# A four-layer transformer on one core: normalisation moved from VectorE to ScalarE, router logits in the shared expert's product, key and query stores in halves, and a new order of all work

## The edit

- The normalised tokens: VectorE's subtract and multiply (64 operations) become one ScalarE activation each, with scale 1/std and bias -mean/std. VectorE negates the means (one small operation per batch), GpSimd multiplies them by 1/std.
- The negated maximum is split by a negating reduction and an addition; the sign of the low part is moved into the constant rows.
- Layer 1's router logits leave the v projection and take 16 unused columns between the shared expert's gate and up columns. ScalarE copies those rows out (one operation per batch), TensorE turns them back (four products per batch).
- In layer 1 a multiplication (flow) and the addition of mn_b move from VectorE to GpSimd, and the expert counts are reduced before they are added up. The shared expert's hidden rows get a second buffer.
- Each store of queries and keys is issued in two halves with a semaphore each, and the loads of heads wait only for their half.
- The order of all parts on each engine, and the choice of PSUM banks, are new; the two tables are left out below but for two lines.

```diff
...
@@ -69,14 +69,14 @@
     },
     "DVE": {
         "set_dve": [(0,)], "tern_scaled": keys(range(12)),
...
-    "turn": "3 72 138 204 372 436 448 470 578 594 620 642 660 715 826 939",
-    "expert_in": "499 500 506 504 513 518 527 521 531 536 542 540 556 558 560 564",
+    "turn": "1 52 144 207 375 432 444 469 582 598 623 646 664 711 829 952",
+    "expert_in": "500 501 507 504 520 519 529 524 540 538 544 542 562 561 569 563",
...
@@ -854,7 +860,7 @@
         pe.wait_ge(*s.loaded("front1"))
         xT = [m.turned(b)[:, kc, tt * P:(tt + 1) * P] for kc in range(KC)]
         products(to[:, 0, :], [(xT[kc], m.wqk1[:, kc, :]) for kc in range(KC)])
-        products(to[:, 1, 0:C + E1], [(xT[kc], m.wv1[:, kc, :]) for kc in range(KC)]).then_inc(*s.done("proj"))
+        products(to[:, 1, 0:C], [(xT[kc], m.wv1[:, kc, :]) for kc in range(KC)]).then_inc(*s.done("proj"))
 
...
@@ -916,6 +922,13 @@
             made = products(to[:, tt * E1:(tt + 1) * E1], [(m.earlier[:, :], m.r["load"][:, tt, :]), (m.ones16[:, :], m.carry[:, :])] + [(m.ones16[:, :], m.r["load"][:, t0, :]) for t0 in range(tt)])
         made.then_inc(*s.done("count"))
 
+    def logit_turn(b):
+        to = bank("logit_turn", b)
+        pe.wait_ge(*at("logit_rows", b))
+        for tt in range(TT):
+            made = mm(to[:, tt * 32:tt * 32 + 32], m.logit_rows[32:STACK, tt * P:(tt + 1) * P], m.ident[32:STACK, 32:STACK], start=True, stop=True)
+        made.then_inc(*s.done("logit_turn"))
+
     def expert_turn(e):
         to = bank("expert_turn", e)
...
@@ -1066,20 +1079,8 @@
         V.bn_aggr(m.moments[:, i, tt, :], m.stats[:, i, tt, :]).then_inc(*dve.up())
         dve.wait_ge(*s.last("stat", [(k, b, t2) for t2 in range(TT - 1)]))
         dve.wait_ge(*dve.own())
+        V.tensor_scalar(m.minus_mean[:, i, :], m.moments[:, i, :, 0], -1.0, None, ALU.mult).then_inc(*dve.up())
         V.tensor_scalar(m.rstd[:, i, :], m.moments[:, i, :, 1], EPS, None, ALU.add).then_inc(*s.done("stat"))
-
-    def norm(k, b, tt):
-        i = b % 2
-        dve.wait_ge(*at("root", k, b))
-        if b >= 2 or k > 0:
-            k2, b2 = (k, b - 2) if b >= 2 else (k - 1, b + 2)
-            dve.wait_ge(*at("turn", k2, b2))
-            if k2 == 1:
-                dve.wait_ge(*s.sent(b2))
-            if k2 == 3:
-                dve.wait_ge(*at("with_xn", b2))
-        V.tensor_scalar(m.normal(k, b)[:, tt, :], m.x[:, b * TT + tt, :], m.moments[:, i, tt, 0:1], m.rstd[:, i, tt:tt + 1],
-                        ALU.subtract, ALU.mult).then_inc(*s.done("norm"))
 
     def cut_low(k, b):
...
@@ -1154,9 +1157,9 @@
         cols = m.minus_max[k][g % 2][:, :].rearrange("p (h i n) -> p h i n", h=2, i=2)
         if 4 * b + g >= 2:
             dve.wait_ge(*s.max_kept(k, *((b, g - 2) if g >= 2 else (b - 1, g + 2))))
-        V.tensor_scalar(cols[:, :, 0], top_, -1.0, None, ALU.mult).then_inc(*dve.up())
-        dve.wait_ge(*dve.own())
-        V.scalar_tensor_tensor(cols[:, :, 1], top_, -1.0, cols[:, :, 0].bitcast(F32), ALU.mult, ALU.subtract).then_inc(*dve.up())
+        V.tensor_reduce(cols[:, :, 0], top_.unsqueeze(3), AX.X, ALU.max, negate=True).then_inc(*dve.up())
+        dve.wait_ge(*dve.own())
+        V.tensor_tensor(cols[:, :, 1], top_, cols[:, :, 0].bitcast(F32), ALU.add).then_inc(*dve.up())
         dve.wait_ge(*dve.own())
         V.transpose(m.max_rows[k][g % 2][:, :].bitcast(F32), m.minus_max[k][g % 2][:, :].bitcast(F32)).then_inc(*s.done("shift"))
 
...
@@ -1249,12 +1252,6 @@
         dve.wait_ge(*dve.own())
         V.reciprocal(keys_, keys_).then_inc(*s.done("norm_inv"))
 
-    def flow(b):
-        grouped = m.inflow[b % 2][:, :, :].rearrange("p t (h d) -> p (t h) d", d=D)
-        dve.wait_ge(*at("flow_kv", b))
-        dve.wait_ge(*at("norm_inv", b))
-        V.tensor_tensor(grouped, grouped, m.norms[b % 2][:, 1, :, :].rearrange("p t h -> p (t h)").unsqueeze(2).to_broadcast([P, TT * H, D]), ALU.mult).then_inc(*s.done("flow"))
-
     def admitted(b):
         to, gate_ = bank("inflow_turn", b), m.gates[b % 2][:, 0:KC, :]
         dve.wait_ge(*at("inflow_turn", b))
...
@@ -1305,12 +1302,6 @@
         V.reciprocal(small("var"), small("var")).then_inc(*dve.up())
         dve.wait_ge(*dve.own())
         V.tensor_tensor(grouped(m.normed), grouped(m.normed), small("var").unsqueeze(2).to_broadcast([P, 2 * H, D]), ALU.mult).then_inc(*s.done("scaled"))
-
-    def finish(b, half_):
-        part, grouped, small = group_views(b, half_)
-        normed = m.normed[b % 2][:, part, :]
-        dve.wait_ge(*at("weighted", b, half_))
-        V.tensor_tensor(normed, normed, m.mn_b[:, :].unsqueeze(1).to_broadcast([P, 2, C]), ALU.add).then_inc(*s.done("finish"))
 
     def gate_rows(b):
...
@@ -1391,9 +1382,10 @@
         to, r = bank("count", b), m.r
         hot, expert, position = r["onehot"][:, :, :, :], r["expert"][:, :, :], r["position"][:, :, :]
         dve.wait_ge(*at("count", b))
-        for tt in range(TT):
-            V.tensor_tensor(m.carry[:, :], m.carry[:, :], r["load"][:, tt, :], ALU.add).then_inc(*dve.up())
+        if b < BATCH - 1:
+            V.tensor_reduce(r["loads"][:, :], r["load"][:, :, :].rearrange("p t e -> p e t"), AX.X, ALU.add).then_inc(*dve.up())
             dve.wait_ge(*dve.own())
+            V.tensor_tensor(m.carry[:, :], m.carry[:, :], r["loads"][:, :], ALU.add).then_inc(*dve.up())
         V.tensor_tensor(r["prod"][:, :, :, :], hot, tiles(to[:, 0:TT * E1]).unsqueeze(2).to_broadcast([P, TT, 2, E1]), ALU.mult).then_inc(*dve.up())
         dve.wait_ge(*dve.own())
         V.tensor_reduce(position, r["prod"][:, :, :, :], AX.X, ALU.add).then_inc(*dve.up())
...
@@ -1568,6 +1560,18 @@
             act.wait_ge(*at("tern_out", j - 3))
         A.activation(t["mag"][:, :], m.tern_raw[j % 4][:, :], ACT.Abs).then_inc(*act.up())
         A.activation(t["sign"][:, :], m.tern_raw[j % 4][:, :], ACT.Sign).then_inc(*s.done("tern_cast"))
+
+    def norm(k, b, tt):
+        i = b % 2
+        act.wait_ge(*at("root", k, b))
+        if b >= 2 or k > 0:
+            k2, b2 = (k, b - 2) if b >= 2 else (k - 1, b + 2)
+            act.wait_ge(*at("turn", k2, b2))
+            if k2 == 1:
+                act.wait_ge(*s.sent(b2))
+            if k2 == 3:
+                act.wait_ge(*at("with_xn", b2))
+        A.activation(m.normal(k, b)[:, tt, :], m.x[:, b * TT + tt, :], ACT.Identity, bias=m.shift[:, i, tt:tt + 1], scale=m.rstd[:, i, tt:tt + 1]).then_inc(*s.done("norm"))
 
     def turned(k, b):
...
@@ -1727,10 +1731,7 @@
         if b >= 2:
             act.wait_ge(*s.last("centre", [(b - 2, h) for h in PAIRS]))
             act.wait_ge(*at("flow_kv", b - 2))
-        A.copy(m.qkv[b % 2][:, tt, :], to[:, :, :].rearrange("p a c -> p (a c)")[:, 0:3 * C]).then_inc(*act.up())
-        if b >= 2:
-            act.wait_ge(*at("route_c", b - 2))
-        A.copy(m.logits[b % 2][:, tt * E1:(tt + 1) * E1], to[:, 1, C:C + E1]).then_inc(*s.done("proj_out"))
+        A.copy(m.qkv[b % 2][:, tt, :], to[:, :, :].rearrange("p a c -> p (a c)")[:, 0:3 * C]).then_inc(*s.done("proj_out"))
 
     def convd(b, kc):
         c = m.conv[b % 2][:, kc, :]
...
@@ -1790,29 +1791,44 @@
     def shared_tanh(k, b, c):
         to, n_rows = bank("shared", k, b, c), (P, I - P)[c]
         act.wait_ge(*at("shared", k, b, c))
-        if b > 0:
-            act.wait_ge(*s.last("out", [(k, b - 1, i) for i in PAIRS]))
+        if k == 1 and b >= 2:
+            act.wait_ge(*s.last("out", [(1, b - 2, i) for i in PAIRS]))
         elif k == 1:
             fresh1(1)
             act.wait_ge(*s.last("low", [(0, BATCH - 1, j) for j in range(UNITS)]))
+            act.wait_ge(*at("mean", BATCH - 1))
             for g in (2, 3):
                 act.wait_ge(*s.max_kept(0, BATCH - 1, g))
+        elif b > 0:
+            act.wait_ge(*s.last("out", [(3, b - 1, i) for i in PAIRS]))
         else:
             act.wait_ge(*s.last("combine", [(b2, tt) for b2 in B for tt in range(TT)]))
-        if (b, c) == (0, 1):
+        if c == 1 and b < (2 if k == 1 else 1):
             act.wait_ge(*at("spare_clear", k))
-        h = m.shared_h[k][0:n_rows, c, :]
+        h = m.shared_h[k][b % 2][0:n_rows, c, :]
         if k == 1:
             A.activation(h, to[0:n_rows, 0, :], ACT.Silu).then_inc(*s.done("shared_tanh"))
         else:
             A.activation(h, to[0:n_rows, 0, :], ACT.Tanh, scale=0.5).then_inc(*s.done("shared_tanh"))
 
+    def logit_rows(b):
+        to = bank("shared", 1, b, 1)
+        act.wait_ge(*at("shared", 1, b, 1))
+        if b > 0:
+            act.wait_ge(*at("logit_turn", b - 1))
+        else:
+            act.wait_ge(*s.last("down", [(BATCH - 1, i) for i in PAIRS]))
+        A.copy(m.logit_rows[32:STACK, :], to[32:STACK, 0, :]).then_inc(*s.done("logit_rows"))
+
     def route_exp(b):
         r = m.r
-        act.wait_ge(*s.last("proj_out", [(b, tt) for tt in range(TT)]))
+        to = bank("logit_turn", b)[:, 0:TT * 32].rearrange("p (t e) -> p t e", e=32)[:, :, E1:2 * E1]
```

(163 more changed lines are left out.)

31 lines of the change are left out of this document (13 added, 18 removed), and 283 rows, old and new, of the table DUE.

## What the kernel has to compute

```python
def layer(x, attn, ffn):                 # four layers, x is (4, 512, 256) f32, 16 heads of 16
    xn = (x - mean(x)) / sqrt(var(x) + 1e-5)      # no weights; one for both branches
    return x + attn(xn) + ffn(xn)

def L0_attn(xn):   # L3_attn: rotary q and k instead of the alibi and the causal mask
    s = q @ k.T / sqrt(16) + slopes * (key_position - 511);  s = where(causal, s, -inf)
    return softmax(s) @ v @ Wo + bo
def L0_ffn(xn):    # ternary-quantised weights
    return rms_norm(silu(xn @ Wgate) * (xn @ Wup)) @ Wdown
def L1_attn(xn):   # no softmax: a gated scan along the tokens
    q, k = l2norm(xn @ Wq.T), l2norm(xn @ Wk.T);  v = xn @ Wv.T
    c = silu(conv4(xn));  ig, gamma, og = sigmoid of (c @ Wig.T, c @ Wg.T, c @ Wog.T) + biases
    mem[t] = gamma[t] * mem[t - 1] + ig[t] * k[t] * v[t]
    return group_norm(group_norm(mem, mn_w, mn_b) * q, gn_w, gn_b) * og @ Wo.T
def L1_ffn(xn):    # 16 experts of 176, top 2, at most 128 tokens each, and one shared expert
    scores = sqrt(softplus(xn @ gate_w.T));  idx = top_k(scores + gate_b, 2)
    return sum(w * expert[idx](xn)) + (silu(xn @ Ws1.T) * (xn @ Ws3.T)) @ Ws2.T
def L2_attn(xn):   # one head of 256;   L2_ffn: weights from spline control points
    return softmax(q @ k.T / 16) @ v @ wo.T
def L3_ffn(xn):    # 8 experts, top 2 by softmax(router), computed densely, and one shared
    return xn + (sigmoid(xn @ g.T) * (xn @ u.T)) @ d.T + sum(comb[e] * expert[e](xn))
```

## Baseline

| | |
|---|---|
| Time, median of 3 (lowest to highest) | 1252.56 us (1252.36 to 1254.79) |
| Profiled execution: its own time, its span | 1257.51 us, 1256.2 us |
| TensorE matmul busy | 1109.2 us, 88% of the span |
| VectorE busy | 896.4 us, 71% |
| ScalarE busy | 603.4 us, 48% |
| GpSimd busy | 483.6 us, 38% |
| Chain that ended last, by engine | PE 59%, DVE 24%, ACT 7%, issue 4%, DMA 3%, POOL 2% |
| Mean granted TensorE clock | 0.947 of full speed |

### Profiler output for the unedited kernel

The page is one execution under the profiler, slowest core; times in us unless marked ns, Lnnn a source line. Parts: engine busy times, 40 slices in busy tenths (PEclk is TensorE's granted clock), DMA queues, the critical chain, the costliest instruction groups (busy, mean ns, idle before and its releaser), DMA issues.

```text
span 1256.2 us, 17319 instructions
## 1 busy us (share of the span) xinstructions
PE 1109.2 (88%) x6524; PEld 721.5 (57%) x6524; DVE 896.4 (71%) x1682; ACT 603.4 (48%) x911; POOL 483.6 (38%) x522
## 2 busy tenths in 40 slices
PE   3579999999999989788779999998798998897998
PEld 1446676755655454565457898987243542543545
DVE  7988777688638998864769636376786787668751
ACT  3425546466467867452224224151166175364473
POOL 5446757367434232401574224234341321141131
PEclk9869999999999989898879999999799998998999
DMA  5616422342540000156532000016516124314220
GB/s 174 222 32 194 136 87 85 119 146 71 146 139 34 0 34 13 66 155 216 168 69 43 1 1 1 1 46 169 160 37 203 52 83 139 103 40 164 70 71 17
DMA packets 85348, 116.44 MB, mean 93 GB/s; under 512 B 28848, under 2 KB 42512, under 8 KB 84496
## 3 DMA queue, kind: packets, MB, share of 16 engines
q1 hardware_dynamic: 47024, 70.30, 17.0%
q0 software_dynamic: 38240, 45.03, 13.8%
HBM read 81.55 MB, written 40.40 MB: 97 GB/s over the span
## 4 chain that ended last, share of the span: by engine, by line
PE 59%; DVE 24%; ACT 7%; issue 4%; DMA 3%; POOL 2%; SPq 0%; DVEq 0%; POOLq 0%; ACTq 0%
PE pair L685 22%; PE bank L685 18%; PE bank L764 6%; DVE max L1149 6%; PE pair L754 5%; PE pair L743 4%; ACT probs L1666 2%; DVE xn L1081 2%; POOL gathered L2053 1%; DMA w_out<-in_experts_out 1%; PE pair L704 1%; DMA qs<-kept_max 1%; DVE mix_h L1548 1%; DVE tern_mask L1036 1%; PE bank L772 1%
## 5 line engine op out<-in xcount | busy, mean ns | idle before, releaser
L1149 DVE TENSOR_REDUCE max<-pair 128x2 f32<-128x1024 f32 (+3 forms) x256 | 252.5, 1020 | 56.4 <-PE pair L743 29.6
L1666 ACT ACTIVATE probs<-pair 128x1024 f32<-128x1024 f32 (+3 forms) x256 | 213.5, 865 | 148.4 <-PE pair L754 140.2
L743 PE MATMUL pair<-ks,qs 64*128 64x512 f32 (+3 forms) x512 | 111.4, 455 | 29.9 <-DVE max L1149 14.7
L754 PE MATMUL pair<-qs,ks 64*128 64x512 f32 (+3 forms) x512 | 108.3, 447 | 16.5 <-DVE max L1149 5.1
L764 PE MATMUL bank<-probs,v 128*32 128x512 f32 (+3 forms) x1024 | 118.5, 540 | 2.4 <-ACT probs L1666 1.3
L1985 POOL TENSOR_TENSOR h_low<-hidden,h_high 128x512 fp32r<-128x512 f32 x64 | 83.4, 1309 | 88.8 <-ACT h_high L1704 88.5
L754 PEld LDWEIGHTS pair<-qs,ks 64*128 64x128 f32 x512 | 47.9, 192 | 94.0 <-ACT probs L1666 31.2
L743 PEld LDWEIGHTS pair<-ks,qs 64*128 64x128 f32 x512 | 50.9, 199 | 83.6 <-DVE max L1149 38.2
L2071 POOL TENSOR_TENSOR h<-mix_h,h 128x512 bf16<-128x512 f32 x48 | 55.2, 1168 | 111.7 <-DMA h<-comb 79.4
L1186 DVE TENSOR_TENSOR x<-bank,x 128x512 f32<-128x512 f32 x32 | 22.0, 688 | 84.1 <-PE bank L685 83.9
L2026 POOL TENSOR_SCALAR_AFFINE_SELECT probs<-probs 128x256 f32<-128x256 f32 x128 | 51.6, 412 | 78.6 <-ACT probs L1666 77.3
(11 more groups left out here) (320 smaller groups left out, 2678.4 us busy)
## 6 DMA issues: line engine op xcount, KB each, us to landing
kept<-q_high SPq DMA_DIRECT2D x32, 512.0 KB, 3.8
qs<-kept POOLq DMA_DIRECT2D x32, 512.0 KB, 4.1
ks<-kept POOLq DMA_DIRECT2D x32, 512.0 KB, 5.0
kept<-q_low SPq DMA_DIRECT2D x16, 512.0 KB, 4.6
expert_in<-in_experts_in SPq DMA_DIRECT2D x16, 352.0 KB, 3.6
expert_out<-in_experts_out SPq DMA_DIRECT2D x16, 256.0 KB, 4.7
h<-comb SPq DMA_DIRECT2D x4, 1024.0 KB, 5.3
x<-in_x SPq DMA_DIRECT2D x4, 512.0 KB, 6.5
```

The costliest lines, as they stand in the source:

```text
L743: made = mm(to[:, hh, 0:n], m.qs[k][slot][r0:r0 + STACK, p, qt * P:(qt + 1) * P], m.ks[k][slot][r0:r0 + STACK, p, 0:n], start=True, stop=k ...
L754: made = mm(to[:, hh, q0:T], m.ks[k][slot][r0:r0 + STACK, p, kt * P:(kt + 1) * P], m.qs[k][slot][r0:r0 + STACK, p, q0:T], start=True, stop ...
L1149: V.tensor_reduce(m.max[:, g % 2, :, p, qt], to[:, :, 0:n], AX.X, ALU.max).then_inc(*s.done("top"))
L1666: A.activation(m.probs[(2 * kt + p) % 4][:, :, q0:T], to[:, :, q0:T], ACT.Exp, scale=0.25).then_inc(*s.done("exp"))
```

## Measured

New time over old: 0.9826, so faster.

| | before | changed |
|---|---|---|
| Median | 1252.9 us | 1231.74 us (1228.76 to 1234.93) |
| Ratio to before, 95% interval | | 0.9826 (0.9812 to 0.984) |
| Profiled execution: time, span | 1257.51, 1256.2 us | 1230.79, 1229.5 us |
| PE, DVE, ACT, POOL busy | 1109.2, 896.4, 603.4, 483.6 us | 1096.5, 864.2, 631.2, 503.0 us |
| Mean granted clock | 0.947 | 0.951 |

The account below looks back on a forecast made before the run. TensorE was taken to bound the whole span, but VectorE the stretches where the change acts. Gains of 5, 2, 5 and 1 us, 13 us in all, less 1 us for longer ways gave 1240.5 us, range 1226 to 1254 us.

Parts of the forecast that it names:

- 1 us of costs: Over the whole path: longer ways through ScalarE and GpSimd, taking 1 us off the 13 us of gains.
- Relief of VectorE: 64 normalisations, 42.7 us, leave VectorE, plus a 4.9 us multiplication in layer 1; counted back: 5, 2 and 5 us.
- The start: TensorE's four waits for normalised tokens, 22.3 us in all, partly at the start: 5 us counted back.
- The maxima: TensorE's 31 waits for maxima, 14.7 us, said to exist because VectorE is late: 2 us counted back.
- Layer 1: VectorE hardly pauses while TensorE stands 8.3 of 30 us; a third of VectorE's relief there comes through: 5 us.
- ScalarE's price: ScalarE, busy for 48% of the span, takes the normalisations: 25 to 30 us of added time, from a 373 ns copy.
- the strongest way to be slower: Fillers held at a layer border or normalisations behind exponentials; TensorE stands 20 us more than it gains: about 1262 us.
- The feared border: At a border of layers the new order holds TensorE's fillers back; part of the 1262 us case; chance of slower 0.14.
- Half stores: Stores of queries and keys issued in halves: perhaps 1 us less waiting for heads.

## Looking back

### Why the prediction came out right, and where its sum was wrong

The forecast was 1240.5 us in a range of 1226 to 1254; the changed kernel took 1231.74. The direction and range held. The sum had 13 us of gains and 1 us of costs, nearly all of it relief of VectorE. The measured gain is 21 us. These are its steps.

**The main cause.** The gain has two parts of about the same size. With the normalisations, the multiplication flow and the addition of mn_b back on VectorE in the new order, the kernel took 1243.12 us: 9.8 us of the gain stay with the new order, together with the router's logits in the shared product, the second buffer and the smaller changes, and taking the three back costs 11.4 us. The order pays without the relief of VectorE. The relief did not pay without the order: in the old order the normalisations moved alone made the kernel slower, 1258.55 us against 1253.86. That is not a rule that the relief needs the order, for by the traces it won 3.8 us in layer 0 there too, and gave them back in layer 3.

**Relief of VectorE: 12 us forecast before costs, 11.4 measured.** The size came out right, but in good part by luck. The start was put at 5 us. TensorE's first wait for normalised tokens fell from 7.2 to 1.9 us. In the new order with all relief undone that wait is 6.8 us, and TensorE runs 5.7 us behind at 150 us, by a count of its finished work. Why the start is slow before is seen in two lines of its timeline (start, length, engine, operation; x4 is four in a row), and what became of it in the last one, of the changed kernel:

```profile
13.35 5.18 DVE L1081 TENSOR_SCALAR xn<-x,moments,rstd 128x256 f32<-128x256 f32 x4
```

```profile
14.74 2.38 POOL L1934 TENSOR_TENSOR wqk_low<-wqk,wqk_high 128x1024 fp32r<-128x1024 f32 x1
```

```profile
10.35 2.08 ACT L1574 ACTIVATE xn<-x,shift,rstd 128x256 f32<-128x256 f32 x4 [1.11 <-POOL shift L1985]
```

VectorE needed 5.18 us for four normalisations, as GpSimd's operations ran beside them; ScalarE needs 2.08 us and starts 3 us earlier.

The maxima were put at 2 us: nearly nothing came. From 150 to 350 us the distance hardly moves (5.7 to 5.8 us), and TensorE waited 13.9 us for maxima after the change against 14.7 before. The forecast took VectorE's share of the wait as lateness in its list. The rows fit a wait for the reduction itself, 1020 ns on average before and after, but no run tried it.

Layer 1 was put at 5 us, as a third of the work taken off VectorE there. No such piecemeal gain is seen: with the relief undone the kernel is 5.8 us behind at the end of layer 0 and still 4.9 us behind when most of the experts are done. Then it falls to 11.0 us behind within 20 us, in which the granted clock averaged 0.66 (1.2 GHz for two thirds of the time) against 1.00 in the changed kernel. So the 5 us came, but as granted clock, which the forecast had no term for. Over all executions the mean clock was 0.9455 with the relief undone and 0.9495 in the changed kernel, an estimate of up to 5 us of the 11.4. What brings it about is open.

**ScalarE's price: 25 to 30 us forecast, 27.8 measured.** That is the rise of its busy time over the whole kernel. The row behind it was wrong: the forecast took the copy of as many columns, 373 ns, but the normalisation, which reads a scale and a bias for each partition, takes 599 ns, 36.0 us in all. VectorE's median was 409 ns, its mean 694. What ScalarE's longer list cost in time was not measured by itself. The Trainium skill, "ScalarE: Activation LUTs", section "What ACT_TABLE_LOAD costs", puts an activation with a pointer bias at about 280 ns plus 0.833 ns a column, and each pointer operand at about 93 ns: an estimate of 586 ns here. By that, the trace agrees (586 to 632 ns, median 598).

**The new order: nothing forecast as a gain, 9.8 us measured with the router.** This is the step that failed. The forecast named the order only as the strongest way to be slower, by holding TensorE's other work back at a border of layers. It priced that way at about 1262 us, which lies outside its own range; TensorE standing 20 us more than it gains would have been 1272.6 us. The rows did not bear a size for the order, but it moved the path's early steps a long way. In layer 0 the change makes the keys before the queries, and the last low part of both is written at 34.0 us instead of 43.0; with the relief undone and the new order kept it is still 36.6. In layer 1 the router's first step for the last batch comes 8 us after its transposed tokens are there (447.3 to 455.2 us), 24 before (467.9 to 492.1), since it no longer stands behind the projections. The last send to the experts starts at 488.3 us instead of 518.5, and at 492.8 with the relief undone. In layer 3 TensorE's wait of 7.9 us for the expert weights is gone in every kernel with the new order, and there in every one with the old (7.9, 7.9 and 10.7 us). Against before, the kernel with the relief undone is 8.4 us ahead at the end of layer 0, 14.1 at the last expert, 7.2 when layer 3's first batch is transposed and 15.1 at the last addition, in a pair of profiled executions that differ by more than the medians do.

Where the sends stand matters as much as the whole change: with them 2 to 38 us later in GpSimd's list and nothing else touched, the kernel took 1252.28 us, the time of before. That list holds the sends and the group norm's product and sum alike, and the run does not part the two. Nor was the router's change parted from the order: it wasn't tried, as the new order takes the router's steps ahead of the projections that gave its logits before.

**The feared border was there, and small.** The forecast feared that TensorE would stand at a border of layers. At the start of layer 2 TensorE waits 18.6 us for normalised tokens, 11.9 before. With these operations back on VectorE in the new order it is 17.1 us, so it is mostly the order that makes it longer. Of the 25 us of lead at the experts' end, 20 were left when layer 3's first batch was transposed.

**Half stores: 1 us forecast, none by themselves.** In the old order the kernel took 1258.44 us with them against 1252.96. In the new order the loads must not wait for both halves: with loads that do, the kernel took 1284.3 us, as the second half is issued only after the store of layer 3's router weights, 6.5 to 14 us after the first, in all four batches. That is what lets the order send the first heads on their way early. From layer 3's first batch transposed to the last addition it takes 412.7 us before and 406.0 after, about as much less as the wait for the expert weights that is gone.

### What to carry to other kernels

Count what a relieved engine gives back at each place where another engine waits for it, and look whether the wait is lateness or the length of one operation. An operation moved to an idle engine in the lists made for the old place can gain nothing, so measure it with the lists made anew as well. Compare the granted clock of both kernels stretch by stretch before a loss is laid to an engine. In a kernel whose engines work through fixed lists, look first at the few long issues on the path, such as sends to experts: a few places in one list were worth 20 us here.

### What the runs showed of the hardware

- Some of VectorE's operations get longer beside GpSimd's. In the trace before, 71 operations of VectorE (lines with at least four of a shape) took over 0.3 us and 30% more than the median of their line and shape, 60.8 us above the medians in all, and 69 of them overlapped an operation of GpSimd other than a DMA issue; of the 1036 others over 0.3 us, 344 did. Normalisations took 0.4 us alone and up to 2.43 us beside the GpSimd operation at 14.74 us above. After the change it was 53 operations and 48.2 us, 51 of them overlapping. None was a reduction, though 125 of the 316 reductions before overlapped such an operation. The 64 normalisations on ScalarE stayed within 586 to 632 ns. The Trainium skill, "GPSIMD Engine Reference", section "1. Specifications", says that GpSimd's SBUF interfaces are shared with VectorE, with contention for some of VectorE's forms; the trace agrees.
- A negating reduction of 16 columns with an addition took 5.3 and 11.2 us for 32 of each, the multiplication by -1 and the fused form before it 11.7 and 12.5 us, so that the split of the maxima became 7.7 us cheaper on VectorE. The medians hardly differ (175 and 169 ns for the first step); the longest multiplication took 2258 ns, the longest reduction 173.
- The granted clock can differ between kernels that do nearly the same on TensorE: after the same 20 us, busy for 19.76 us at full clock, TensorE had 0.66 in one kernel and 1.00 in the other over the next 20 us.
